# A third buffer for the output chunks of a convolution and codebook kernel

## The edit

`OUTS = 3` chunk buffers instead of two. The third is a part of `landing`: the first 512 values per partition of its last quarter, where the band sums `z` lie. Buffers, gather semaphores and store semaphores are now taken modulo `OUTS`, the waits count accordingly, and ScalarE waits once, at group 4, for the band sums to have been read.

```diff
+OUTS = 3
...
+        outb = [outc[:, 0, :], outc[:, 1, :], landing[:, 3 * JN * ROWS:3 * JN * ROWS + CW]]
...
-        s_gather = [sem(f"s_gather{i}") for i in range(2)]
+        s_gather = [sem(f"s_gather{i}") for i in range(OUTS)]
-        s_store = [sem(f"s_store{i}") for i in range(2)]
+        s_store = [sem(f"s_store{i}") for i in range(OUTS)]
...
-            return 16 * CTILES // 2 * (c // 2 + 1)
+            return 16 * CTILES // 2 * (c // OUTS + 1)
...
-                dst = outc[:, j // 2 % 2, :].rearrange("p (j g w c) -> p w j g c", j=2, g=4, w=2, c=CH)
+                dst = outb[j // 2 % OUTS].rearrange("p (j g w c) -> p w j g c", j=2, g=4, w=2, c=CH)
...
                     if j % 2 == 0:
-                        wait(act, s_store[j // 2 % 2], 16 * (j // 4))
+                        wait(act, s_store[j // 2 % OUTS], 16 * (j // 2 // OUTS))
+                    if j == 2 * (OUTS - 1):
+                        act.wait_ge(s_band, 2)
...
-                act.wait_ge(s_gather[c % 2], gathered(c))
+                act.wait_ge(s_gather[c % OUTS], gathered(c))
...
-                act.dma_start(ov[0, :, :, c * CW:(c + 1) * CW],
-                              outc[:, c % 2, :]).then_inc(s_store[c % 2], 16)
+                act.dma_start(ov[0, :, :, c * CW:(c + 1) * CW], outb[c % OUTS]).then_inc(s_store[c % OUTS], 16)
...
-                    dve.wait_ge(s_gather[j // 2 % 2], gathered(j // 2 - 2))
+                    dve.wait_ge(s_gather[(j // 2 - 2) % OUTS], gathered(j // 2 - 2))
...
-                    outc[:, j // 2 % 2, w * CH:(w + 1) * CH], None, codebook[:, :],
+                    outb[j // 2 % OUTS][:, w * CH:(w + 1) * CH], None, codebook[:, :],
```

More of the change, by code:

```diff
@@ L585, in store_last_half @@
             eng.wait_ge(s_pcopy, JN)
-            eng.dma_start(ov[0, e, :, OUT_LAST], outc[e * ROWS:(e + 1) * ROWS, 1, CW // 2:CW]).then_inc(s_slast, 16)
+            eng.dma_start(ov[0, e, :, OUT_LAST], outb[(XCHUNKS - 1) % OUTS][e * ROWS:(e + 1) * ROWS, CW // 2:CW]).then_inc(s_slast, 16)
         def reorder(src, k, w):
@@ L672, in store_first_half @@
             def store_first_half():
-                sp.wait_ge(s_gather[1], gathered(XCHUNKS - 1) - 16 * BLK)
+                sp.wait_ge(s_gather[(XCHUNKS - 1) % OUTS], gathered(XCHUNKS - 1) - 16 * BLK)
                 sp.wait_ge(s_pcopy, JN - 1)
-                sp.dma_start(ov[0, :, :, OUT_FIRST], outc[:, 1, 0:CW // 2]).then_inc(s_slast, 16)
+                sp.dma_start(ov[0, :, :, OUT_FIRST], outb[(XCHUNKS - 1) % OUTS][:, 0:CW // 2]).then_inc(s_slast, 16)
             def raw_page(p):
@@ L760, in _ @@
             store_last_half(sp, 0)
-            for i in range(2):
-                sp.wait_ge(s_store[i], 16 * (XCHUNKS // 2 - i))
+            for i in range(OUTS):
+                sp.wait_ge(s_store[i], 16 * len([c for c in range(XCHUNKS - 1) if c % OUTS == i]))
             sp.wait_ge(s_slast, 16 * 3)
@@ L1578, in gather @@
                 nc.gpsimd.indirect_dma_start(
-                    outc[:, j // 2 % 2, w * CH:(w + 1) * CH], None, codebook[:, :],
+                    outb[j // 2 % OUTS][:, w * CH:(w + 1) * CH], None, codebook[:, :],
                     bass.IndirectOffsetOnAxis(at, 0), compute_op=ALU.add)\
-                    .then_inc(s_glast if j == JN - 1 else s_gather[j // 2 % 2], 16)
+                    .then_inc(s_glast if j == JN - 1 else s_gather[j // 2 % OUTS], 16)
             def gathers(j):
```

## The computation

```python
x = x + _L0_conv_ref(_gn(x), ...)      # wavelet bands, a chain of small convolutions, inverse wavelet
x = x + _L1_conv_ref(_gn(x), codebook) # nearest of 512 codebook rows for every pixel

def _L1_conv_ref(x, codebook):
    xf = x.reshape(b * h * w, d)                       # d = 32 channels
    dists = x_sq - 2.0 * (xf @ codebook.T) + c_sq
    idx = jnp.argmin(dists, axis=1)
    return codebook[idx].reshape(b, h, w, d)
```

## The kernel as it stood

| | |
|---|---|
| time, median of 3 runs | 379.69 us (379.46 to 380.19) |
| the profiled execution's own time | 381.01 us |
| its span on the slowest core (core 4) | 379.2 us |
| spans of the eight cores | 375.5 to 379.2 us |
| mean granted TensorE clock, by core | 0.869 to 0.888 of full speed |
| busy: TensorE / VectorE / ScalarE / GpSimd | 305.4 / 273.0 / 151.3 / 151.1 us |
| share of DMA out<-outc in the chain that ended last | 9% of the span |

### One profiled run, no edit

How to read it: one execution, slowest core, us unless ns; L and a number is a source line. 1 busy time by engine, 2 the same in 40 slices (tenths; PEclk the granted TensorE clock), 3 DMA queues, 4 the chain that set the end, 5 groups by cost and what they waited for, 6 DMA issues and landing times.

```text
span 379.2 us, 4451 instructions; the slowest of 8 cores (375.5 to 379.2 us)
## 1 busy us (share of the span) xinstructions
PE 305.4 (81%) x1302; PEld 209.8 (55%) x1310; DVE 273.0 (72%) x612; ACT 151.3 (40%) x281; POOL 151.1 (40%) x177
## 2 busy tenths in 40 slices
PE   6989999999999999997954778577675758585841
PEld 3977777777777877776852334233342324242420
DVE  4876316532474678899297899889797989798780
ACT  2760214300230224331138566365565656563540
POOL 1710000000000000058345987757575776757454
PEclk9999999999999999999885596978696888778685
DMA  6515992441111132144000233424233242323022
GB/s 135 179 43 145 235 234 56 93 120 35 36 48 43 41 78 69 41 96 112 21 2 15 54 59 58 82 53 67 47 57 68 46 69 49 69 47 55 6 34 35
DMA packets 32520, 26.84 MB, mean 71 GB/s; under 512 B 17392, under 2 KB 28784, under 8 KB 32496
## 3 DMA queue, kind: packets, MB, share of 16 engines
q1 hardware_dynamic: 21714, 22.04, 23.2%
q0 software_dynamic: 9216, 1.05, 6.0%
q10 hardware_dynamic: 1566, 3.47, 3.4%
HBM read 11.02 MB, written 2.10 MB: 35 GB/s over the span
## 4 chain that ended last, share of the span: by engine, by line
PE 41%; DVE 25%; DMA 11%; issue 10%; ACT 6%; SPq 2%; POOL 2%; ACTq 1%; POOLq 1%; DVEq 0%
PE ring L946 31%; DMA out<-outc 9%; DVE top L1436 6%; DVE landing L1469 4%; ACT landing L1155 3%; PE ring L866 2%; PE score L946 2%; DVE landing L1357 2%; DVE found L1441 2%; SPq L699 2%; PE ring L847 2%; PE score L847 1%; POOL outc L1578 1%; DVE direct L1449 1%; DVE hfp L1357 1%
## 5 line engine op out<-in xcount | busy, mean ns | idle before, releaser
L1436 DVE MAX8 top<-score 128x8 f32<-128x512 f32 x112 | 72.3, 680 | 2.3 <-PE score L840 2.3
L946 PE MATMUL ring<-hfp,wring 128*128 128x512 f32 x288 | 70.2, 404 | 0.5 <-ACT hfp L1172 0.5
L840 PE MATMUL score<-cst,yst 98*128 98x512 f32 x112 | 59.5, 591 | 8.2 <-DVE cst L1412 4.2
L1578 POOL DMA_INDIRECT outc<-in_codebook,direct x32 | 50.0, 1561 | 37.8 <-DVE direct L1449 32.4
L1155 ACT ACTIVATE landing<-score,top 128x512 bf16<-128x512 f32 x80 | 54.9, 712 | 23.3 <-DVE top L1436 18.0
L946 PEld LDWEIGHTS ring<-hfp,wring 128*128 128x128 f32 x288 | 54.0, 188 | 15.8 <-issue 1.2
L1578 POOL DMA_INDIRECT outc<-in_codebook,third x32 | 49.7, 1553 | 13.3 <-issue 13.3
L1282 DVE CAST wring<-outc 128x384 fp32r<-128x384 f32 (+2 forms) x40 | 14.4, 360 | 46.1 <-DMA outc<-in_weights 24.2
L847 PE MATMUL score<-landing,weighted 128*128 128x512 bf16 x47 | 16.4, 466 | 29.8 <-ACT landing L1155 29.8
L1033 ACT ACTIVATE landing<-ring,prm 128x512 f32<-128x512 f32 x18 | 12.3, 688 | 70.2 <-PE ring L946 69.4
L840 PEld LDWEIGHTS score<-cst,yst 98*128 98x128 f32 x112 | 25.3, 237 | 24.9 <-issue 10.2
(11 more groups left out here) (177 smaller groups left out, 494.1 us busy)
## 6 DMA issues: line engine op xcount, KB each, us to landing
outc<-in_weights SPq DMA_DIRECT2D x34, 192.0 KB, 2.6
yst<-yh SPq DMA_DIRECT2D x120, 32.0 KB
hfp<-hfp SPq DMA_DIRECT2D x12, 255.0 KB, 5.8
landing<-in_x SPq DMA_DIRECT2D x8, 256.0 KB, 7.5
yst<-yl SPq DMA_DIRECT2D x60, 32.0 KB
out<-outc ACTq DMA_DIRECT2D x7, 256.0 KB
sidep<-hfp SPq DMA_DIRECT2D x12, 127.5 KB, 2.7
sidep<-hfp ACTq DMA_DIRECT2D x12, 127.5 KB, 2.4
```

Source lines behind the costliest of these rows:

```text
L840: nc.tensor.matmul(work[BANK_OF_TILE[k]], yst[0:KST, j % YSLOTS, g, wp], cst[0:KST, :], start=True, stop=True).then_inc(s_tile, 1)
L946: t = nc.tensor.matmul(sums[GBANK[key]][:, 0:width, :], wring[rows, p % NR, PLACE[tap, int(term == WLOW)], :], src[rows], start=(i == firs ...
L1436: nc.vector.max(top8[:, k, :], work[BANK_OF_TILE[k]]).then_inc(s_top, 1)
L1578: nc.gpsimd.indirect_dma_start(outc[:, j // 2 % 2, w * CH:(w + 1) * CH], None, codebook[:, :], bass.IndirectOffsetOnAxis(at, 0), compute_o ...
```

## Timing with the edit

New time over old: 0.9562, so faster.

The kernel with three buffers takes 363.28 us (median, 362.79 to 363.55), against 379.9 us before (379.46 to 380.19). The ratio is 0.9562, with a 95% interval of 0.9545 to 0.9579: faster by 16.6 us. Some executions of a kernel, changed or not, take about 3% longer at a lower granted TensorE clock (one of the kernel before took 392.07 us, with 0.80 to 0.83 on four cores); every ratio here leaves them out, while a median of an experiment may include one or two.

The account below looks back on a forecast made before the run. The prediction took VectorE and ScalarE's six store stops to pace the last stage. Between a floor of about 12 to 13 us and a ceiling of 18 us it took 14 us: 379.7 - 14 = 365.7 us, between 362 and 370.

Parts of the forecast that it names:

- six stops of ScalarE: Last stage, even groups from j = 4: ScalarE waits 15.5 us for stores before copying; with three buffers the stops disappear.
- some 20 us more to land: Last stage: with a third buffer each store has some 20 us more before the copy, against stops of at most 3.2 us.
- count of groups: Last stage: the copy at group j waits for a store issued four groups earlier instead of two.
- The collision: Last stage, behind a stop: VectorE's comparisons coincide with GpSimd's subtraction and take 2.09 us instead of 1.14 us.
- the ceiling: Largest gain, collisions gone too: two groups in 17.8 instead of 20.8 us, 3 us times six, 18 us.
- the discount: Gain taken as 14 us, below 18 us, as GpSimd and TensorE have only about a microsecond of slack per group.
- a floor of 12 to 13 us: Smallest gain in the last stage: VectorE's idle time, about 12 to 13 us over six stops.
- The strongest way to the other side: Collisions in every group cost 8 us, the small-transfer queue 5 to 6: 380 us; within 0.2% 0.03, slower 0.02.

## Afterwards

### Why the prediction was right, and where its size was off

**What bounds the stage.** The prediction said that the last stage is paced by VectorE and by six stops of ScalarE, which may not write an output chunk before the store of two chunks back has landed. This held. With three buffers but the old wait put back, the kernel took 0.9987 of the time before, so whatever else is in the change is worth 0.35% at most, by the interval. With two buffers and stores a quarter as large it took 0.9551, the same as the changed kernel's 0.9562. The main cause of the 16.6 us is that wait: 15.5 us of stops on ScalarE, behind which VectorE sat idle for 11.5 us in five and 1.8 us in the sixth. The time predicted was 365.7 us, between 362 and 370; 363.28 us lies inside, nearer to its lower end.

**The loop behind the stop.** The stop was not a loss beside a bound engine but part of a loop. The chain of waits of the kernel before shows it (start us, us, what):

```profile
278.62 8.57 DMA out<-outc
...
287.26 0.07 ACT outc L1132
```

A store took 8.57 us to land, the copy followed at once, and about 12.2 us later (278.62 - 266.46) the next store was issued: 20.8 us for two groups, while VectorE had 18.6 us of work in them, and 17.7 us once undisturbed. Two pieces of this loop were shortened one at a time, and each brought time: stores of a quarter of the size brought the whole gain, and issuing the store 2.2 us earlier in ScalarE's order brought 12.0 us, without any new buffer.

**The third buffer makes the wait vanish.** The prediction argued that a store would get some 20 us more to land, against stops of 3.2 us at most. No stop is left in the trace. Its count of groups was off: it said that the copy waits for a store issued four groups earlier instead of two. By the code and the traces, the store was issued one group earlier (278.62 us, for the copy at 287.26) and is now issued three groups earlier:

```profile
272.00 0.53 ACTq L1152 DMA_DIRECT2D out<-landing  x1
...
296.13 0.26 ACT L1134 COPY landing<-ring 128x128 f32<-128x128 f32 x1
```

The difference is two groups either way, so the argument stands. A store now has 24.1 us from its issue to the copy instead of 8.6 us, 15.5 us more and not 20, as two groups take only 17.8 us and the copy no longer comes late.

**The collision.** The prediction saw that the one-hot comparison of VectorE took 2.09 us behind a stop, where it ran at the same time as a subtraction of GpSimd, and 1.14 us elsewhere, and put it in the ceiling only. It went away in every group: from 227 to 327 us of the trace after the change the four comparisons of a group take 1.14 to 1.36 us and end 0.92 to 0.94 us ahead of the subtraction. That the subtraction, and not the stop, makes them long shows in the kernel before at its sixth stop (start, us, instruction, idle time before). Its last subtraction begins at 342.96 us, and the comparisons behind the last stop, with none left to meet, are short:

```profile
352.22 1.14 DVE L1469 TENSOR_SCALAR landing<-landing,kown 128x512 bf16<-128x512 f16 x4 [2.52 <-ACT landing L1162]
```

Behind the other five stops they took 1.66 to 2.44 us. The longest single comparison was 1325 ns before the change, against a median of 343; it is 634 ns after. Cutting the subtraction to an eighth of its columns, with the stops left in, made the kernel 1.0% faster (0.6 to 1.4%), though part of what the comparisons gave back turned into new waits of VectorE. The Trainium skill, page "SBUF — State Buffer", section "Who interferes with whom", says that VectorE in a two-port mode, which a `tensor_scalar` can enter, contends with GpSimd for a shared pair of memory ports: whoever issues first has the pair for the whole instruction, and the other is fully blocked. The trace agrees as far as it goes: a single comparison was held up for about 1.0 us (1325 - 343 ns), within the 1.33 us of a subtraction, and the four of a group took up to 2.44 us where others took 1.13 to 1.41 us. Which mode the comparison ran in is not shown. With the subtraction cut to an eighth the longest comparison took 620 ns, although the timeline still gives that subtraction 0.85 to 1.04 us.

**The step that failed is the discount.** From a floor of 12 to 13 us (idle time) and a ceiling of 18 us (3 us for each of six pairs), the prediction took 14 us, "GpSimd and TensorE have only about a microsecond of slack per group at that pace". They took nothing back: a pair of groups went from 20.81 to 17.80 us, by the full 3.01 us, of which 2.12 us were idle time of VectorE and 0.89 us faster work, 0.76 us of it in the comparisons. In five pairs VectorE is busy for 88.66 of 88.99 us. The slack was also larger than the prediction had it: of the 17.80 us of a pair GpSimd is busy for 13.91 us and TensorE for 14.24 us, about as long as before, which leaves 1.9 and 1.8 us per group. The term was mis-sized at 14 us where 16.6 us were measured. From the copy of group 3 to that of group 15 the two profiled executions differ by 17.8 us, from 359.10 - 234.09 = 125.0 to 340.81 - 233.59 = 107.2 us, against 17.5 us between these executions as a whole (381.01 and 363.55 us); the medians are 16.6 us apart.

**The ceiling was right partly by luck.** The prediction put two groups at 17.8 us, and 17.80 us was measured. But its own rows do not add up to that: twice the undisturbed group of 8.8 us is 17.6 us, and 20.8 us less the 2.49 us of idle time and 0.95 us of collision is 17.4 us. An undisturbed group takes 8.90 us after the change.

**The strongest way to the other side**, comparisons that collide in every group and a tighter queue of small transfers, did not come about, and no wait of VectorE from either is in the trace.

### What to carry to other kernels

When an engine waits for a store before it may write a buffer again, add up the loop: issue to landing, and landing to the next issue. If that is longer than what the busiest engine needs for the same work, the difference is what another buffer, an earlier issue or a faster store can bring. Here the idle time of the busiest engine was less than the gain, 2.12 of 3.01 us a pair, because the stop had also pushed its work into a collision. An undisturbed group in the same trace gave the pace that was reached (8.8 us, against 8.90 us measured). By this case, a discount for other engines is in place only where one of them would be busy for longer than the time it has.

### What the runs showed of the hardware that was not expected

TensorE is no bound here, yet its granted clock followed the stops. The kernel before in two stretches of ten microseconds, behind a stop and ahead of one (start and end, length, busy us of TensorE, its weight loads, VectorE, ScalarE and GpSimd with the number of instructions, granted TensorE clock as a share of full speed, DMA share, GB/s):

```profile
267.00:277.00 10.00, 7.75 (x27) 4.22 (x28) 8.32 (x21) 6.30 (x14) 5.41 (x5) 0.66 0.22 41
277.00:287.00 10.00, 6.44 (x28) 3.14 (x28) 10.00 (x26) 4.85 (x9) 7.74 (x7) 0.94 0.38 68
```

Products of TensorE in these two stretches. The first comes after an idle time; the other two lines are the four products each that look up codebook rows with the one-hot matrix:

```profile
268.11 0.89 PE L847 MATMUL score<-landing,weighted 128*128 128x512 bf16 x3 [3.39 <-ACT landing L1155]
...
270.71 1.94 PE L866 MATMUL ring<-landing,cparts 128*96 128x512 bf16 x4 [0.74 <-DVE landing L1469]
...
279.64 1.06 PE L866 MATMUL ring<-landing,cparts 128*96 128x512 bf16 x4 [0.48 <-DVE landing L1469]
```

After TensorE had stood idle for 3.39 us ahead of 268.11 us, the clock granted over the stretch was 0.66, a mix of its two levels of 1.2 and 2.4 GHz, and the four products of the look-up took 1.94 us; in the stretch at 0.94 they took 1.06 us. With the stops gone the clock is 0.81 to 0.90 in every pair of groups, against 0.74 to 0.80. What this alone is worth was not measured apart from the stops.

The first chunk store that ScalarE issues in the last stage costs it more than the later ones. Before the change the issue took 1.39 us for the first and 0.52 to 0.58 us for the other six, and on each of the eight cores the first took 1.00 to 1.39 us. With the store moved ahead of ScalarE's marks of the maxima the first took 1.30 us on the slowest core, and 0.52 to 0.58 us for the rest. Why is not shown.
